# A graph network kernel whose last layers wait for the scattered rows: edge lists in 96-row transfers, later lookup codes, no barrier before the edge stage

## The chip, the core and the metric

The kernel runs on one core of a Trainium2 chip. The metric is the time of one execution on the device in microseconds (us). The core has TensorE (PE, with its weight loads shown as PEld), VectorE (DVE), ScalarE (ACT), GpSimd (POOL), and SyncE (SP), which here only issues DMAs. ACT issues DMAs too, and POOL issues the indirect ones, which gather or scatter single rows by a list of indices. Each engine works through its own instructions in order; between engines there are only semaphores.

## The reference

```
x:  100000 x 64        src, dst: 25000 edges, sorted by dst        edge_attr: 25000 x 32
# first part: normalized neighbour sum
deg  = 1 + count(src);  dinv = rsqrt(deg);  w = dinv[src] * dinv[dst]
y    = segment_sum(w * x[src], dst) + dinv^2 * x
x1   = layernorm(x + y)
# second part: messages over the edges, then a layer on every node
h    = gelu([x1[src], x1[dst], edge_attr] @ W_m1 + b_m1)
m    = gelu(h @ W_m2 + b_m2)
box  = segment_sum(m, dst)
c    = gelu([x1, box] @ W_c1 + b_c1)
out  = layernorm(x1 + (x1 + gelu(c @ W_c2 + b_c2)))
```

Only nodes that are the destination of an edge get a neighbour sum or a box. For all others both parts reduce to work on single rows.

## The kernel before

The nodes are cut into 49 chunks of 2048 (128 partitions of 16 nodes; the last chunk fills 106 partitions), the edges into 49 chunks of 4 tiles of 128. The code is written by hand, engine by engine. `each_chunk` unrolls a stage, and `c.back(k)` lets an engine work on chunk c - k in step c, so the order of instructions on an engine is that of the source. There is no scheduler. The stages are these.

1. **Start** (lines 391 to 1070). SP loads the destinations as 98 rows of 256 with their neighbours (`rwin`, lines 394 to 400). ACT loads the sources in the same form twice: `rsrc` (482) for the histogram of degrees and `rsorted` (486) for the index lists. DVE makes `rows` from them: last edge of a node, equal neighbours (1032, 1033), and in `place` the numbers for a lookup of degrees; PE transposes them into the index columns `idx`, which POOL's indirect DMAs use. If the edges are not sorted, a branch sorts them first; here it is skipped.
2. **Histogram** (721, 1025, 1026). PE counts the sources in 196 tiles.
3. **Dense layers**. For every chunk `dense` normalizes the rows as if there were no neighbours, and stores them to `x1t` in memory (544). For the first 31 chunks (`early`, NOW = 31) it then runs the two layers on PE and stores the final `out` (551). For the last 18 (`late`) it stops there and stores the rows a second time, to `x1m` (547). Four buffers `x_in` hold the chunks, and the load of a chunk (477) waits until the stores of the chunk four ahead of it in the same buffer have landed (585 to 589).
4. **Sums** (`sums_pass`). The neighbour sums by edge chunks. POOL has gathered `x[src]` and `x[dst]` since the start. The degrees are looked up on PE (824) with codes that ACT makes from rows of lookup numbers (`codes`, 534), four chunks ahead; the rows come from SP (444 to 452), which issues the next ones once the codes two steps back are made. The codes of the first two steps are made inside the dense stage, in the steps of chunks 41 and 42. The updated rows go to `x1t` by POOL's scatter (1490). ACT loads the first four late chunks from `x1m` in step 4 (617 to 622), behind a wait for the stores.
5. **Late layers** (`dense_late`). The two layers for the 18 late chunks, from `x1m`. Rows of nodes with a neighbour sum are computed here from the unchanged row, and are overwritten in stage 6.
6. **Edge stage** (`messages`). A barrier of the four engines (`r_start`, 456, 660, 866, 1327) stands in front. SP loads the edge attributes and marks (458 to 468), in buffers of the late layers. PE, ACT and DVE work backwards through the edge chunks; DVE's line 1374 writes the results to `x_all`. POOL first gathers all updated source rows (`sources_in`, 1502), once its scatter has landed, then scatters the results to `out` (`results_out`, 1511), a chunk once its result is there.

## Time and profile before

| | |
|---|---|
| median of 3 runs | 1473.85 us (1473.14 to 1475.58) |
| the profiled execution | 1476.55 us, its span 1474.9 us |
| DVE busy | 1163.6 us, 79% |
| PE busy | 1084.3 us, 74% |
| POOL busy | 1079.3 us, 73% |
| ACT busy | 882.9 us, 60% |
| chain that ended last | PE 30%, POOL 19%, issue 15%, DVE 13%, ACT 10%, DMA 10% |

A share of busy time is a mean over six stages, so it does not say what bounds one of them. "issue" in the chain is time in which an engine waited for nothing that the profile shows; POOL has 0.3 us of it between any two indirect DMAs. All times below are us from the span's start. In rows of a timeline the time in brackets is what the engine stood idle before the row, and who ended it.

### The profile page before, as it was taken

The page shows a single profiled execution, that of the slowest core. Times are in us where ns is not written, and L with a number is a line of the kernel's source. Part 1 is how long each engine was busy: PE and PEld are TensorE (multiplying, and loading weights), DVE is VectorE, ACT ScalarE, POOL GpSimd, SP SyncE. Part 2 cuts the span into 40 slices and gives each one's busy share as a digit, 9 for nine tenths or more (in the row PEclk, how much of TensorE's full clock was granted, in tenths as well). Part 3 has the DMA queues.
Part 4 walks back from the last instruction along what each step waited for, and adds up shares of the span by engine and source line. Part 5 has one row for each costly group of instructions (what it writes and reads, how often), then busy time and mean ns, then how long its engine had stood idle before and what let it go on. Part 6 is the DMA issues. An engine that isn't in the chain of part 4 may idle for free.

```text
span 1474.9 us, 25154 instructions
## 1 busy us (share of the span) xinstructions
PE 1084.3 (74%) x6947; PEld 677.9 (46%) x6947; DVE 1163.6 (79%) x3897; ACT 882.9 (60%) x1782; POOL 1079.3 (73%) x1048
## 2 busy tenths in 40 slices
PE   3993777777771112888888885788857999999970
PEld 1221344434430102887878784344433555555540
DVE  5997899999998985899999997255653777777760
ACT  1992666666661123788888885566633666666640
POOL 3887777777777777777655655777777777777775
PEclk9995999999995555999999997699987999999995
DMA  6102456555667674633333320245334332322300
GB/s 167 32 20 50 151 193 189 173 177 189 192 192 258 223 237 134 144 64 73 74 72 74 73 71 30 66 137 153 109 98 99 80 79 77 77 75 70 73 25 7
DMA packets 118957, 165.06 MB, mean 112 GB/s; under 512 B 57286, under 2 KB 74603, under 8 KB 118751
## 3 DMA queue, kind: packets, MB, share of 16 engines
q10 hardware_dynamic: 32839, 99.32, 19.6%
q1 hardware_dynamic: 53068, 34.56, 11.3%
q0 software_dynamic: 32928, 29.73, 9.3%
q8 instruction: 54, 0.88, 0.3%
q14 instruction: 68, 0.56, 0.1%
HBM read 91.89 MB, written 77.51 MB: 115 GB/s over the span
## 4 chain that ended last, share of the span: by engine, by line
PE 30%; POOL 19%; issue 15%; DVE 13%; ACT 10%; DMA 10%; ACTq 0%; POOLq 0%; DVEq 0%; SPq 0%
POOL out_dram L1511 10%; POOL x_all L1502 9%; PE ps L824 8%; PE ps L792 6%; PE ps L721 6%; DMA x_all<-x1t,idx 4%; PE ps L798 4%; PE ps L776 4%; ACT zT L534 2%; PE ps L765 2%; DVE xT L1207 2%; ACT zT L582 2%; DMA x1m<-x_in 2%; ACT outb L534 2%; DVE v_e L1249 2%
## 5 line engine op out<-in xcount | busy, mean ns | idle before, releaser
L1463 POOL DMA_INDIRECT x_all<-in_x_dram,idx x392 | 426.6, 1088 | 140.6 <-issue 119.2
L1490 POOL DMA_INDIRECT x1t<-x_all,idx x196 | 193.1, 985 | 108.0 <-issue 107.1
L1511 POOL DMA_INDIRECT out_dram<-x_all,idx x196 | 203.7, 1039 | 59.7 <-issue 58.2
L1502 POOL DMA_INDIRECT x_all<-x1t,idx x196 | 201.0, 1025 | 61.4 <-issue 52.1
L824 PE MATMUL ps<-xT,zT 128*128 128x196 f16 x1400 | 131.4, 255 | 72.9 <-ACT zT L534 72.9
L792 PE MATMUL ps<-xT,wx_d 64*96 64x512 f32 x392 | 139.2, 645 | 42.3 <-ACT cT L571 26.6
L824 PEld LDWEIGHTS ps<-xT,zT 128*128 128x128 f16 x1400 | 123.8, 100 | 76.6 <-ACT zT L534 55.2
L824 PE MATMUL ps<-xT,outb 128*128 128x196 f16 x1344 | 123.6, 252 | 5.1 <-ACT outb L534 5.1
L824 PEld LDWEIGHTS ps<-xT,outb 128*128 128x128 f16 x1344 | 116.9, 99 | 7.8 <-ACT outb L534 5.5
L534 ACT ACTIVATE zT<-cT,step_r 128x896 f16<-128x896 f16 (+2 forms) x108 | 97.7, 974 | 36.8 <-PE ps L824 19.0
L577 ACT ACTIVATE sq<-x_in 128x1024 f32<-128x1024 f32 x49 | 51.5, 1051 | 106.5 <-DVE x_in L1160 106.5
L776 PE MATMUL ps<-centre,zT 128*128 128x128 f32 x784 | 100.3, 283 | 13.8 <-DVE outb L1183 9.6
L798 PE MATMUL ps<-cT,wc 96*64 96x512 f32 x392 | 105.2, 642 | 3.6 <-ACT cT L652 3.6
L765 PE MATMUL ps<-ident,x_in 128*128 128x128 f32 x392 | 57.1, 292 | 67.9 <-ACT zT L582 38.9
L534 ACT ACTIVATE outb<-cT,step_r 128x896 f16<-128x896 f16 (+2 forms) x104 | 93.8, 972 | 21.2 <-PE ps L824 18.0
L776 PEld LDWEIGHTS ps<-centre,zT 128*128 128x128 f32 x784 | 95.7, 199 | 15.8 <-issue 15.8
L765 PEld LDWEIGHTS ps<-ident,x_in 128*128 128x128 f32 x392 | 45.7, 149 | 111.0 <-DVE x_in L1176 62.3
L792 PEld LDWEIGHTS ps<-xT,wx_d 64*96 64x96 f32 x392 | 36.9, 163 | 107.8 <-issue 100.8
L721 PE MATMUL ps<-outb 128*128 128x392 bf16 x392 | 82.8, 341 | 1.9 <-DVE outb L1026 1.6
L1358 DVE TENSOR_TENSOR_SCAN x_in<-x_in,ps 64x512 f32<-64x512 f32 x49 | 62.9, 1284 | 23.9 <-PE ps L906 21.6
L571 ACT ACTIVATE cT<-ps,bc 96x512 f32<-96x512 f32 x124 | 77.8, 678 | 2.1 <-PE ps L792 2.0
L1207 DVE SCALAR_TENSOR_TENSOR xT<-iota_cf,lcol,ps 128x196 f32<-128x196 f16 x196 | 70.2, 415 | 8.0 <-PE ps L824 8.0
(184 smaller groups left out, 2557.1 us busy)
## 6 DMA issues: line engine op xcount, KB each, us to landing
x_in<-in_x_dram ACTq DMA_DIRECT2D x48, 512.0 KB, 4.2
x1t<-x_in ACTq DMA_DIRECT2D x48, 512.0 KB, 4.7
out_dram<-outb ACTq DMA_DIRECT2D x48, 512.0 KB
x_in<-next_t SPq DMA_DIRECT2D x49, 256.0 KB, 3.4
x1m<-x_in ACTq DMA_DIRECT2D x17, 512.0 KB, 4.4
x_in<-x1m ACTq DMA_DIRECT2D x17, 512.0 KB, 4.6
x_all<-in_x_dram,idx POOLq DMA_INDIRECT x392
cT<-look_t SPq DMA_DIRECT2D x49, 128.0 KB
```

The source lines that it names most:

```text
L534: ins = act.activation(l_hot[c.slot][:, i, looked(c)], l_row[:, c.slot, looked(c)], ACT.Sign, bias=step_r[:, i:i + 1])
L721: mm = pe.matmul(hist[:, b, :], ha[slot], hb[slot][:, b * half:(b + 1) * half], start=first, stop=last)
L765: mm = pe.transpose(ps_xT[:, i, (k % 4) * P:(k % 4 + 1) * P], x_in[:, n.slot, k * P:(k + 1) * P], ident[:, :])
L776: mm = pe.matmul(ps_z[s][:, k * P:(k + 1) * P], zT[:, s, k * P:(k + 1) * P], centre[:, :], start=True, stop=True)
L792: pe.matmul(ps[0:HC, 2 + half, :], wx_d[half * D:(half + 1) * D, :], xT[half * D:(half + 1) * D, s, i * 512:(i + 1) * 512], start=True, st ...
L798: mm = pe.matmul((ps_o2 if n.late() else ps_xT)[half * D:(half + 1) * D, i, :], wc2[0:HC, :], cT[0:HC, half * FREE + i * 512:half * FREE + ...
L824: mm = pe.matmul(ps_look[unit % 3][i], l_hot[b.slot][:, g, t * P:(t + 1) * P], steps[:, g, a, :], start=g == 0 and a == 0, stop=g == LQ - ...
L1207: ins = dve.scalar_tensor_tensor(l_sel[t], iota_cf[:, 0:LC], at_col[:, tile:tile + 1], ps_look[unit % 3][i], ALU.is_equal, ALU.mult, accum ...
L1463: pool.indirect_dma_start(x_e[:, c, t, h, :], None, x, at(c, h * TPC + t)).then_inc(g_x[c % 4], 16)
L1490: pool.indirect_dma_start(x1t, at(c, 2 * TPC + t), x_e[:, c, t, 1, :], None, bounds_check=N - 1, oob_is_err=False).then_inc(q_sc[c % 4], 16)
L1502: pool.indirect_dma_start(x_e[:, k, t, 0, :], None, x1t, at(k, t)).then_inc(r_ga[n % 4], 16)
L1511: pool.indirect_dma_start(out, at(k, 3 * TPC + t), x_e[:, k, t, 0, :], None, bounds_check=N - 1, oob_is_err=False).then_inc(r_sc[n % 4], 16)
```

## The change

It has five parts.

- The destinations are loaded as 96 rows in one transfer and two single rows. The sources are loaded as 96 rows and two single ones, once: `rsorted` is gone, its place becomes a scratch (`rtm3`), and `rsrc` is kept. The clamp of the sources to the last node, which `rsorted` had by its fill, is now an instruction.
- The codes of the first two steps of the sums are made by ACT in the steps 49 and 50 of the dense stage, not 41 and 42.
- `x1m` is gone. The late layers load from `x1t`. As their rows of updated nodes are overwritten in any case, it does not matter which version they read, but the scatter must not be under way. So ACT now waits for the landing of all scatters, and loads the first four late chunks behind the sums.
- The barrier in front of the edge stage is gone. `late_then_edges` runs the last four steps of the late layers and the first of the edge stage in turns on PE, DVE and ACT. The hazards are covered by single waits in the first edge step, and SP loads the edge lists once the last late chunk is through PE.
- The edge attributes move from `sq` to `cT`.

```diff
+def late_then_edges(late, edges):
+    each_chunk(late, 4, 0, NOW)
+    for k in range(CH + 4):
+        if k < 4:
+            late(Chunk(4, (CH + k) // 4, (CH + k) % 4))
+        edges(Chunk(4, k // 4, k % 4))
...
-        rsorted = xT[0:ROWS, 1, 0:RE].bitcast(I32)
+        rtm3 = xT[0:ROWS, 1, 0:RE].bitcast(I32)
-        eattr = [sq[:, 1, i * TPC * DE:(i + 1) * TPC * DE] for i in range(4)]
+        eattr = [cT[:, i * TPC * DE:(i + 1) * TPC * DE] for i in range(4)]
...
-            sp.dma_start(rwin[1:ROWS - 2, :], bass.AP(dst.tensor, RE - 1, [[RE, ROWS - 3], [1, RE + 2]])).then_inc(s_win, 16)
             sp.wait_ge(s_edge, 3)
-            sp.dma_start(rwin[ROWS - 2:ROWS - 1, :],
-                         dst[edge - RE - 1:edge + 1].rearrange("(q e) -> q e", q=1)).then_inc(s_win, 16)
+            sp.dma_start(rwin[1:ROWS - 1, :], bass.AP(dst.tensor, RE - 1, [[RE, ROWS - 2], [1, RE + 2]])).then_inc(s_win, 16)
...
             each_chunk(rows_in, 2, 0, -AHEAD)
-            sp.wait_ge(r_start, 3)
+            sp.wait_ge(d_T, 2 * CH)
+            sp.wait_ge(d_o, CH)
...
-            act.dma_start(rsrc[0:full, :], src[0:full * RE].rearrange("(q e) -> q e", e=RE)).then_inc(s_hsrc, 16)
+            act.dma_start(rsrc[0:full - 1, :], src[0:(full - 1) * RE].rearrange("(q e) -> q e", e=RE)).then_inc(s_hsrc, 16)
+            act.dma_start(rsrc[full - 1:full, :],
+                          src[(full - 1) * RE:full * RE].rearrange("(q e) -> q e", q=1)).then_inc(s_hsrc, 16)
...
-            act.dma_start(rsorted[0:full, :], src[0:full * RE].rearrange("(q e) -> q e", e=RE)).then_inc(s_rows, 16)
-            act.wait_ge(s_rows, 32)
-            act.wait_ge(s_win, 64)
+            act.wait_ge(s_hsrc, 48)
+            act.wait_ge(s_win, 48)
...
-                if n.late():
-                    dst_ap, parts = x_chunk(n.n, x1m)
-                    act.dma_start(dst_ap, x_in[0:parts, n.slot, :]).then_inc(d_st1m[n.slot], 16)
...
                 if nxt.real() and nxt.after(4):
                     act.wait_ge(d_st1[nxt.slot], 16 * nxt.turn)
-                    if late_before(nxt.slot, nxt.n):
-                        act.wait_ge(d_st1m[nxt.slot], 16 * late_before(nxt.slot, nxt.n))
...
-                if c.n in (NOW + 10, NOW + 11):
-                    codes(Chunk(2, -AHEAD // 2, c.n - NOW - 10))
+                if c.n in (CH, CH + 1):
+                    codes(Chunk(2, -AHEAD // 2, c.n - CH))
...
-                src_ap, parts = x_chunk(n, x1m)
+                src_ap, parts = x_chunk(n, x1t)
...
-                if c.n == 4:
-                    for i in range(4):
-                        act.wait_ge(d_st1[i], 16 * ((CH - 1 - i) // 4 + 1))
-                        act.wait_ge(d_st1m[i], 16 * late_before(i, CH))
-                    for n in range(NOW, NOW + 4):
-                        load_late(n)
             each_chunk(sums_pass, 2, 5, 2 - AHEAD)
             act.sem_inc(m_start, 1)
             act.wait_ge(m_start, 3)
+            for i in range(4):
+                act.wait_ge(d_st1[i], 16 * ((CH - 1 - i) // 4 + 1))
+                act.wait_ge(q_sc[i], 64 * ((CH - 1 - i) // 4 + 1))
+            for n in range(NOW, NOW + 4):
+                load_late(n)
...
-            each_chunk(dense_late, 4, 4, NOW)
-            act.sem_inc(r_start, 1)
-            act.wait_ge(r_start, 3)
-            each_chunk(messages, 4, 4)
+            late_then_edges(dense_late, messages)
...
             dve.wait_ge(s_sorted, 1)
-            dve.wait_ge(s_rows, 32)
-            dve.tensor_copy(rows[:, 0, :], rsorted)
+            dve.tensor_scalar(rows[:, 0, :], rsrc, float(N - 1), None, ALU.min)
...
-            place(rsorted, rscol, rlook[1], 11)
+            then(dve.tensor_scalar(rtmp, rsrc, float(N - 1), None, ALU.min), s_ri, 12)
+            place(rtmp, rscol, rlook[1], 12)
```

On ACT, the end of the dense stage read as follows before: in each step the store of a finished chunk to `x1t`, that to `x1m`, the square, and the load of the next chunk (106 rows for the last one).

```order
L477 DMA x_in<-in_x_dram 106x1024
L544 DMA x1t<-x_in 128x1024
L547 DMA x1m<-x_in 128x1024
L577 ACTIVATE sq<-x_in 128x1024
L544 DMA x1t<-x_in 128x1024
L547 DMA x1m<-x_in 128x1024
L577 ACTIVATE sq<-x_in 128x1024
L544 DMA x1t<-x_in 128x1024
L547 DMA x1m<-x_in 128x1024
L544 DMA x1t<-x_in 106x1024
L547 DMA x1m<-x_in 106x1024
L534 ACTIVATE zT<-cT,step_r 128x384 x4
```

The last row is the first set of codes of the sums stage itself, the third in all. In the changed kernel the same place on ACT reads:

```order
L481 DMA x_in<-in_x_dram 106x1024
L546 DMA x1t<-x_in 128x1024
L576 ACTIVATE sq<-x_in 128x1024
L546 DMA x1t<-x_in 128x1024
L576 ACTIVATE sq<-x_in 128x1024
L546 DMA x1t<-x_in 128x1024
L536 ACTIVATE zT<-cT,step_r 128x384 x4
L546 DMA x1t<-x_in 106x1024
L536 ACTIVATE outb<-cT,step_r 128x384 x4
L536 ACTIVATE zT<-cT,step_r 128x384 x4
```

The stores to `x1m` are gone, and two sets of codes have moved in beside the last two stores. On PE, the seam between the late layers (`centre` is their last matmul) and the edge stage (it begins with the transposes of `x_all`) was this before:

```order
L792 MATMUL ps<-xT,wx_d 96x512 x4
L798 MATMUL ps<-cT,wc2 64x512 x4
L776 MATMUL ps<-centre,zT 128x128 x16
L905 MATMUL ps<-ident,x_all 128x128 x4
L906 MATMUL ps<-ident,sq 128x128
L878 MATMUL ps<-x_in,wm1 80x512
L881 MATMUL ps<-xT,wme 80x128 x4
```

And in the changed kernel, at the same seam of PE:

```order
L786 MATMUL ps<-xT,wx_d 96x512 x4
L792 MATMUL ps<-cT,wc2 64x512 x4
L770 MATMUL ps<-centre,zT 128x128 x8
L902 MATMUL ps<-ident,x_all 128x128 x4
L903 MATMUL ps<-ident,cT 128x128
L770 MATMUL ps<-centre,zT 128x128 x8
L871 MATMUL ps<-x_in,wm1 80x512
L874 MATMUL ps<-xT,wme 80x128 x4
```

The centring of the last late chunk now stands behind the first transposes of the edge stage, and so behind the wait for the edge lists.

## Rows read from the trace of the kernel before

**Rows 1.** Timeline of POOL, 895:985: start, length, instruction, idle before it and releaser.
```profile
919.47 0.98 POOL L1490 DMA_INDIRECT x1t<-x_all,idx  x1 [1.59 <-issue]
...
938.77 0.98 POOL L1490 DMA_INDIRECT x1t<-x_all,idx  x1 [0.30 <-issue]
941.69 0.99 POOL L1502 DMA_INDIRECT x_all<-x1t,idx  x1 [1.94 <-DMA x1t<-x_all,idx]
```

**Rows 2.** Waits of POOL, 941:1475: total us, times, longest.
```profile
POOL out_dram L1511 <- DVE x_all L1374: 0.3, 1, 0.3
```

**Rows 3.** Timeline of POOL, scatter of results.
```profile
1445.17 0.98 POOL L1511 DMA_INDIRECT out_dram<-x_all,idx  x1 [0.30 <-issue]
```

**Rows 4.** Timeline of DVE, edge stage, result of edge chunk 45.
```profile
1425.05 0.42 DVE L1374 TENSOR_TENSOR x_all<-ps,sm 128x256 f32<-128x256 f32 x1
```

**Rows 5.** Timeline of DVE, start.
```profile
6.12 0.42 DVE L973 TENSOR_TENSOR zT<-xT 98x256 f32<-98x256 int32 x1 [1.92 <-DMA xT<-in_dst_dram]
...
11.02 0.29 DVE L978 TENSOR_SCALAR xT<-xT 98x256 int32<-98x256 int32 x1 [4.01 <-DMA xT<-in_src_dram]
...
14.45 0.35 DVE L1017 COPY hcol<-ps 128x196 f32<-128x196 f32 x1
19.47 0.43 DVE L1032 TENSOR_TENSOR zT<-xT 98x256 f32<-98x256 int32 x1 [4.67 <-DMA xT<-in_src_dram]
```

**Rows 6.** Timeline, start, issues by SP and ACT.
```profile
0.93 0.38 SPq L394 DMA_DIRECT2D xT<-in_dst_dram  x1
...
1.76 0.58 ACTq L482 DMA_DIRECT2D xT<-in_src_dram  x1
```

**Rows 7.** Chain that ended last, 540:600: start, length, what.
```profile
542.07 6.30 DMA x1m<-x_in
...
548.43 11.71 DMA x_in<-in_x_dram
...
573.58 9.33 DMA cT<-look_s
```

**Rows 8.** Timeline of DVE, end of the dense stage.
```profile
539.21 1.22 DVE L1176 SCALAR_TENSOR_TENSOR x_in<-drstd,x_in 128x1024 f32<-128x1024 f32 x1
...
544.25 1.22 DVE L1170 TENSOR_REDUCE dsum<-sq 128x16 f32<-128x1024 f32 x1 [0.57 <-ACT sq L577]
...
560.17 1.22 DVE L1146 TENSOR_REDUCE dsum<-x_in 128x16 f32<-128x1024 f32 x1 [5.95 <-DMA x_in<-in_x_dram]
```

**Rows 9.** Timeline of ACT, same stretch and the first codes.
```profile
543.16 1.06 ACT L577 ACTIVATE sq<-x_in 128x1024 f32<-128x1024 f32 x1 [5.79 <-DVE x_in L1160]
...
567.04 0.33 ACTq L544 DMA_DIRECT2D x1t<-x_in  x1
...
570.18 0.25 ACTq L544 DMA_DIRECT2D x1t<-x_in  x1
...
571.06 2.13 ACT L534 ACTIVATE zT<-cT,step_r 128x384 f16<-128x384 f16 x4 [7.11 <-DVE x_in L1176]
...
582.93 3.84 ACT L534 ACTIVATE zT<-cT,step_r 128x896 f16<-128x896 f16 x4 [7.72 <-DMA cT<-look_s]
```

**Rows 10.** DMA issues, 430:580: KB each, median us to landing.
```profile
x1t<-x_in ACTq DMA_DIRECT2D x17, 512.0 KB, 3.5
```

**Rows 11.** Timeline of PE, an early lookup.
```profile
521.36 4.10 PE L824 MATMUL ps<-xT,outb 128*128 128x196 f16 x24 [5.15 <-ACT outb L534]
```

**Rows 12.** Timeline of PE, late layers' start and end, first edge chunk.
```profile
927.50 1.97 PE L765 MATMUL ps<-ident,x_in 128*128 128x128 f32 x8 [7.57 <-ACTq L625]
...
1084.87 1.94 PE L798 MATMUL ps<-cT,wc 96*64 96x512 f32 x8 [0.20 <-ACT cT L652]
...
1115.50 1.09 PE L905 MATMUL ps<-ident,x_all 128*128 128x128 f32 x4 [18.84 <-DMA sq<-attrs]
```

**Rows 13.** The page's DMA issues: KB each, median us to landing.
```profile
x_in<-x1m ACTq DMA_DIRECT2D x17, 512.0 KB, 4.6
```

More of the change, by code:

```diff
@@ L97, in build @@
         x1t = nc.dram_tensor("x1t", (N, D), F32).ap()
-        x1m = nc.dram_tensor("x1m", (N, D), F32).ap()
         deg_t = nc.dram_tensor("deg_t", (CH * NCH, 1), F32).ap()
@@ L288, in build @@
         d_st1 = [sem(f"d_st1_{i}") for i in range(4)]
-        d_st1m = [sem(f"d_st1m{i}") for i in range(4)]
         d_xm = [sem(f"d_xm{i}") for i in range(4)]
@@ L680, in messages @@
                     act.wait_ge(r_tm, c.n + 1)
+                    if c.n == 0:
+                        act.wait_ge(d_zT, CH)
                     if c.n >= 4:
@@ L886, in messages @@
                         pe.wait_ge(r_out, z.n - 1)
+                    else:
+                        pe.wait_ge(d_out, CH)
                     for t in range(TPC):
@@ L903, in messages @@
                         pe.wait_ge(r_et, c.n)
+                    else:
+                        pe.wait_ge(d_Ts, 2 * CH)
                     for t in range(TPC):
@@ L956, in _ @@
             dve.memset(rsrc, OFF).then_inc(s_hfill, 1)
-            dve.memset(rsorted[last, :], 0).then_inc(s_edge, 1)
             dve.memset(sort_i[0:1, 0:1], -1).then_inc(s_guard, 1)
@@ L980, in _ @@
             dve.wait_ge(s_rank, 3)
-            dve.tensor_scalar(rsrc, rsrc, 11, 4, ALU.arith_shift_right, ALU.logical_shift_left).then_inc(s_rank, 1)
+            dve.tensor_scalar(rtm3, rsrc, 11, 4, ALU.arith_shift_right, ALU.logical_shift_left).then_inc(s_rank, 1)
             dve.wait_ge(s_rank, 4)
-            dve.tensor_tensor(rows[:, 7, :], rsrc, rtm2, ALU.add).then_inc(s_hidx, 1)
+            dve.tensor_tensor(rows[:, 7, :], rtm3, rtm2, ALU.add).then_inc(s_hidx, 1)
             dve.tensor_copy(rows[:, 6, :], rtmp).then_inc(s_hidx, 1)
```

40 lines of the change are left out of this document (16 added, 24 removed).

## The prediction, made before the changed kernel had run

> **What bounds the kernel now.** The page's shares come first, then the chain of waits, then the engines' timelines at the places where the chain changes hands. The page puts GpSimd (POOL) at 73% busy, below VectorE (DVE) at 79%, which hides the point. Read by stage, POOL's indirect DMAs are the clock of the whole last third: 196 gathers of source rows and 196 scatters of results. The timeline of POOL [rows 1] shows its scatter of the updated rows waiting for the last time before 919.47 us (1.59 us idle); from there 16 scatters follow at 1.286 us each, the last one lands, and the gathers start at 941.69. From 941.69 to the last scatter POOL never waits for another engine longer than the 0.3 us that lie between its instructions anyway [rows 2]. So 941.69 to the end is 533 us of POOL alone, and nothing done in the late layers or in the edge stage can shorten it.
>
> How much the edge stage may slip is read in [rows 3, 4]. POOL needs the fourth last chunk (number 45) at 1445.17, while DVE finishes it at 1425.05 + 0.42 = 1425.5. The slack there is 19.7 us.
>
> So the forecast is one question: how much sooner does the last updated row reach POOL? Everything ahead of 919 us is a chain DVE, ScalarE (ACT), TensorE (PE), and all that follows moves with it.
>
> **The start.** DVE's timeline [rows 5] and the two queues [rows 6] tell it. DVE reads the destinations at 6.12, then idles 4.01 us until 11.02 for the first copy of the sources (issued at 1.76 in 97 rows, so 9.3 us), works to 14.80, and idles 4.67 us until 19.47 for the second copy. The change drops the second copy: the next instruction can follow the index copies, 14.45 + 0.35 + 0.04 = 14.84. That is 19.47 - 14.84 = 4.6 us. The flag's branch of GpSimd that the step also waits for is passed before that, since the index copies follow the same flag on DVE.
>
> The first copy now goes in 96 rows and one. The trace has no 96-row copy. The nearest rows bound it: 97 rows take 9.3 us, which saves nothing more; the 95-row copy of the destinations, issued at 0.93, had landed with its three small ones by 6.12, at most 5.2 us. Sources that land 5.2 us after 1.76 are there at 6.96, and DVE is not ready for them before 6.12 + 2 x 0.46 = 7.04 (two instructions on the destinations, 0.42 us and a gap each). Then the whole wait of 11.02 - 7.04 = 4.0 us goes. I take the 95-row end, since both copies have the same kilobyte rows and 95 is as near as 97. Against it stands one added clamp on DVE before the second set of lookup numbers, priced as the instruction of its form at 11.02 (0.29 us) with its gap, 0.3 us. Sum: 4.6 + 4.0 - 0.3 = **8.3 us**, with 4.3 as the low end and 9 as the high one (the destinations go in three pieces instead of four). The copy of the edge attributes (3.1 MB) now starts earlier, beside the weights' copies and the branch; the weights are needed only behind the histogram, so it is hidden unless it delays the branch.
>
> What the two ends mean can also be told by the Trainium skill, "DMA: Bandwidth & Descriptors", section "Why a DMA increments its semaphore by 16 and not by 1": the number of DMA engines of a transfer is the largest one up to 16 that divides its rows, so 97 rows would use one and 95 rows five. By that rule 96 rows use all 16, the whole sum below stays 11.8 us, and the 7.8 us that it would be at the low end are out; no row of this trace shows the engines of a transfer, and the sum does not use it.
>
> **The histogram and the dense layers** (to 554 us) keep their work. The copy x1m is stored for the last 18 chunks, but DVE, which sets the pace there, does not wait for it up to 554 us: its only gap a chunk is 0.57 us for ACT's square [rows 8]. I cost this at nothing.
>
> **The last load.** The exception is chunk 48 [rows 7 to 9]. ACT may reload a buffer when its stores have landed. The store of x1m issued at 542.07 takes 6.30 us, so the load of chunk 48 leaves at 548.43; it takes 11.71 us, and DVE idles 5.95 us until 560.17. Without x1m the load waits for the store of x1t of chunk 44 alone. DVE finishes that chunk at 539.21 + 1.22 = 540.43; the store lands in the 3.5 us median of this stretch [rows 10], 543.9, and ACT's square before the load ends at 543.16 + 1.06 = 544.22. The load leaves at 544.3, 4.1 us sooner, and with the same 11.71 us lands at 556.0. DVE wants it at 554.22, so 1.8 us of wait are left and **4.1 us** go. If the load is quicker in the lighter traffic all 5.95 go.
>
> **Lookup codes later.** Before, ACT makes the first two sets of codes some fifty us ahead, where nobody waits for ACT; now it makes them behind the stores of chunks 47 and 48 (567.04 and 570.18 before, 562.9 and 566.1 now, in the time of before without the start's shift). A set of 384 columns takes 2.13 us [rows 9]: the first ends at 565.4, and as PE's lookup of 24 matmuls took 4.10 us [rows 11], that ends at 569.5. The second codes end at 568.6, their lookup at 573.6. The third codes need the first lookup and rows that SP fetches only once the first codes are done: 569.6 to 571.7, against 571.06 to 573.19 before. So of the 4.1 us only 1.4 are left at this point: the move alone costs 2.7 us. The fourth codes end at 573.6 + 2.1 = 575.7.
>
> What follows is again a wait for rows. Before, the rows for chunk 0 are issued at 573.2, land after 9.33 us, and ACT idles 7.72 us until 582.93 [rows 7, 9]. Now they are issued at 571.7. With 9.33 us they land at 581.1, which gains 1.8; with the 3.5 us of a store they would be there before the fourth codes are finished, and the gain is limited to 582.93 - 575.7 = 7.2. The row transfers of before ran right behind the stores of x1t and x1m of the last chunk, which has 106 rows, as many as the load that took 11.71 us. The store of x1m is gone and that of x1t began 4 us sooner, so I take 7.8 us, between the two and nearer to the measured row: 579.5, a gain of **3.5 us** at codes of chunk 0. From there the lookups run at 6.7 us a chunk as before and carry it to 919 us.
>
> **Late layers and edges.** Their first loads used to be issued early in the sums; now ACT waits until the scatter has landed (941), issues four loads, and the first lands after the 4.6 us median [rows 13], at 945.6. PE starts then, not at 927.50 [rows 12], 18.1 us late. The late layers' last matmul then ends at 1084.87 + 1.94 + 18.1 = 1104.9. Before, edges began 28.7 us behind that matmul, at 1115.50, after a barrier and 18.84 us of idle PE. Now PE, DVE and ACT run the last layers and the first edges in turns and the edge lists are loaded from 1104.9 on. If nothing of the 28.7 us is hidden the edge stage is 18.1 us late; if the edges start with their lists after a 4.6 us load it is 6 us early. Both are under the slack of 19.7 us, so this costs nothing at the end. Its cover is that slack: past it each us counts in full.
>
> **Sum**, against the profiled execution of 1476.55 us (span 1474.9): 8.3 + 3.5 = 11.8 us less, 1464.8. The median of the runs, 1473.85, lies 2.7 below that execution; taken from it the forecast is **1462 us**, 0.8% faster. From what one measurement of this kernel can tell, a change under 0.2% (2.9 us) counts as none.
>
> **Rivals.**
> - *The lookups start as soon as the codes allow* (rows land in under 4 us): gain 8.3 + 7.2 = 15.5, 1458.4. For it: without x1m half of the stores are off the queues there. Against: the gathers of POOL run on. Chance 0.17.
> - *The 96-row copy is no quicker*: 4.3 + 3.5 = 7.8, 1466. Chance 0.10.
> - *The codes become a chain*: each set waits 9.33 us for rows that only the set two before releases. Third codes at 565.4 + 9.3 = 574.7 to 576.8, rows for chunk 0 then at 586.1, 3.2 us later than before: 8.3 - 3.2 = 5.1 less, 1468.7. For it: 9.33 us measured just there. Against: half of the stores that shared the queues with those rows is gone. Chance 0.13.
> - *Nothing reaches the end* (within 0.2%): the slow branch at the start and the chain together eat it, 1472. Chance 0.04.
> - *Slower*: POOL runs out of edge results. Place: chunk 45's result and its slack of 19.7 us. Past that slack each us of slip lengthens POOL's scatter, and the gain of 11.8 is used up at a slip of 19.7 + 11.8 = 31.5 us; from there the kernel is slower. The late start gives 18.1 with all of the 28.7 us kept. If in the new order PE's last centring, which now stands behind the wait for the edge lists, and the steps of DVE and ACT that need it, make PE pay its 18.84 us of idle time a second time, the slip is 36.9, 5.4 over the point: 1479.2. For it: three engines now run two stages in turns, in order. Against: the overlap should take from the 28.7 us, not add to them. Chance 0.03.
>
> **How the numbers follow.** The forecast's own case holds 0.53, from 1459.5 to 1464.5. The range of 8 in 10 takes in the quick lookups, the slow copy and most of the chain: 1457 to 1468.5. Faster by over 0.2%: 0.53 + 0.17 + 0.10 + 0.13 = 0.93; within: 0.04; slower: 0.03.
>
> **What the next profile would show.** The first instruction on equal neighbours near 10.9 us and the histogram 8 us sooner, or at 14.8 if 96 rows are slow. The idle time of DVE before chunk 48 near 2 us. The step from the last x1 chunk to ACT's first codes of 896 columns near 13.5 us, where it was 12.8. POOL's gathers starting 12 us sooner, at 930, and ending in one unbroken run. A wait of POOL for edge results in its scatter, or gathers starting where they did, would prove it wrong.

## The result, and the profile after

The changed kernel took 1456.07 us, the median of 4 runs (1453.51 to 1460.64), against 1473.49 us for the kernel before (1470.70 to 1475.58): a ratio of 0.9881, 95% interval 0.985 to 0.9913. It is faster, by 17.4 us, where 11.8 were forecast, and it lies 0.9 us below the low end of the range. Two further sets of runs, below, gave ratios of 0.9901 and 0.9899. Over all three sets the gain is some 13 to 17 us.

| | after | the forecast's point |
|---|---|---|
| median of the runs | 1456.07 us | 1462 |
| the profiled execution, its span | 1460.64 us, 1458.6 us | |
| DVE, PE, POOL, ACT busy | 1164.3, 1077.7, 1079.9, 882.2 us | |
| first instruction on equal neighbours | 9.35 us | 10.9 |
| idle of DVE ahead of the last dense chunk | 0.1 us | 1.8 |
| first gather | 925.44 us | 930 |

The engines did the same work (before: 1163.6, 1084.3, 1079.3, 882.9 us). What went is idle time, at two places above all. The start, in the timeline of DVE (start, length, instruction, idle before it and releaser), to be held against [rows 5]:

```profile
4.55 0.63 DVE L971 TENSOR_TENSOR zT<-xT 98x256 f32<-98x256 int32 x1 [0.77 <-DMA xT<-in_dst_dram]
5.55 0.28 DVE L976 TENSOR_SCALAR xT<-xT 98x256 int32<-98x256 int32 x1
...
8.97 0.35 DVE L1015 COPY hcol<-ps 128x196 f32<-128x196 f32 x1
9.35 0.43 DVE L1029 TENSOR_TENSOR zT<-xT 98x256 f32<-98x256 int32 x1
```

Both waits for sources (4.01 and 4.67 us) are gone: the second and the fourth row have no idle time before them at all. And the wait for the destinations is shorter, 0.77 in place of 1.92 us, so all begins 1.57 us sooner. That was not in the sum.

The last dense chunk, in DVE's timeline and in the chain of waits, to be held against [rows 7, 8]:

```profile
537.34 1.21 DVE L1144 TENSOR_REDUCE dsum<-x_in 128x16 f32<-128x1024 f32 x1
...
544.36 1.22 DVE L1144 TENSOR_REDUCE dsum<-x_in 128x16 f32<-128x1024 f32 x1
```

```profile
533.28 11.05 DMA x_in<-in_x_dram
...
556.94 7.40 DMA cT<-look_s
```

The load leaves at 533.28, takes 11.05 us, lands at 544.33, and DVE takes it 0.03 us later. From one x-sum (DVE's first sum over a chunk, which waits for its load) to the next are 7.02 us, where the chunks ahead of it have a pace of 6.85; in the first trace of the kernel before, DVE stood 5.95 us there. Why the load left so early is in ACT's timeline:

```profile
533.22 1.06 ACT L576 ACTIVATE sq<-x_in 128x1024 f32<-128x1024 f32 x1 [5.79 <-DVE x_in L1158]
533.28 0.28 ACTq L481 DMA_DIRECT2D x_in<-in_x_dram  x1
...
551.73 2.13 ACT L536 ACTIVATE zT<-cT,step_r 128x384 f16<-128x384 f16 x4 [3.60 <-DVE x_in L1174]
...
554.79 2.13 ACT L536 ACTIVATE outb<-cT,step_r 128x384 f16<-128x384 f16 x4 [0.93 <-DVE x_in L1174]
558.00 2.13 ACT L536 ACTIVATE zT<-cT,step_r 128x384 f16<-128x384 f16 x4 [1.08 <-PE ps L818]
564.37 2.13 ACT L536 ACTIVATE outb<-cT,step_r 128x384 f16<-128x384 f16 x4 [4.24 <-DMA cT<-look_s]
566.65 3.84 ACT L536 ACTIVATE zT<-cT,step_r 128x896 f16<-128x896 f16 x4 [0.15 <-DMA cT<-look_s]
```

The issue stands 0.06 us behind the start of a square of 1.06 us. The queue instruction is behind the square in the program, but does not wait for its end. (The store of chunk 44, which the load has to wait for, had landed at 533.17.) The rest of these rows are the lookup codes: four sets of 384 columns, one wait of 4.24 us for rows (issued at 556.94, 7.40 us on the way), and the first 896 columns at 566.65, which is 16.3 us earlier than in [rows 9].

The end of the kernel is POOL's alone, as before [rows 1, 2]. First its timeline around the last scatter of nodes and the first gather, then its waits from 925 to 1459 (us in total, times, longest):

```profile
903.19 0.98 POOL L1484 DMA_INDIRECT x1t<-x_all,idx  x1 [1.48 <-issue]
...
922.50 0.98 POOL L1484 DMA_INDIRECT x1t<-x_all,idx  x1 [0.30 <-issue]
925.44 0.99 POOL L1496 DMA_INDIRECT x_all<-x1t,idx  x1 [1.96 <-DMA x1t<-x_all,idx]
```

```profile
POOL out_dram L1505 <- DVE x_all L1369: 0.3, 1, 0.3
POOL x_all L1496 <- DVE x_all L1369: 0.3, 1, 0.3
```

The gathers start 16.25 us earlier than before, the span ends 16.3 us earlier, and there is no wait for an edge result between. The late layers and the seam, in PE's timeline, against [rows 12]:

```profile
928.49 1.94 PE L759 MATMUL ps<-ident,x_in 128*128 128x128 f32 x8 [24.85 <-issue]
...
1085.13 1.94 PE L792 MATMUL ps<-cT,wc 96*64 96x512 f32 x8 [0.20 <-ACT cT L647]
1087.00 2.05 PE L770 MATMUL ps<-centre,zT 128*128 128x128 f32 x16
1090.39 0.63 PE L902 MATMUL ps<-ident,x_all 128*128 128x128 f32 x4 [1.34 <-issue]
```

PE starts its late layers where it did (928.49, before 927.50), though it waits for the scatters, since the scatters end that much sooner. The edges begin 5.3 us behind the start of the last matmul of the late layers (L792, 1085.13), where they began 30.6 us behind it (L798, 1084.87).

### The profile page after: what moved, and what is told of

Same layout as the page of the kernel before. It is cut to its first block, busy times and chain, and to the rows that moved or that the text cites. A ratio compares the mean times of both kernels' runs of the same rounds, so it can differ in the third digit from the quotient of the medians.

```text
span 1458.6 us, 25134 instructions
## 1 busy us (share of the span) xinstructions
PE 1077.7 (74%) x6947; PEld 672.7 (46%) x6947; DVE 1164.3 (80%) x3897; ACT 882.2 (60%) x1782; POOL 1079.9 (74%) x1048
## 4 chain that ended last, share of the span: by engine, by line
PE 31%; POOL 20%; issue 15%; DVE 15%; ACT 11%; DMA 7%; POOLq 0%; DVEq 0%; SPq 0%; ACTq 0%
POOL out_dram L1505 10%; POOL x_all L1496 9%; PE ps L818 8%; PE ps L786 6%; PE ps L715 6%; DMA x_all<-x1t,idx 5%; PE ps L792 4%; PE ps L770 4%; ACT outb L536 4%; PE ps L759 2%; DVE xT L1205 2%; ACT zT L581 2%; DVE v_e L1247 2%; ACT t_e L606 1%; ACT cT L570 1%
## 5 line engine op out<-in xcount | busy, mean ns | idle before, releaser
L536 ACT ACTIVATE outb<-cT,step_r 128x896 f16<-128x896 f16 (+2 forms) x104 | 93.8, 972 | 24.8 <-PE ps L818 19.2
L792 PE MATMUL ps<-cT,wc 96*64 96x512 f32 x392 | 105.0, 641 | 3.6 <-ACT cT L647 3.6
L1310 DVE SCALAR_TENSOR_TENSOR zT<-xT,zT 128x1024 f32<-128x1024 f32 x18 | 22.1, 1226 | 77.4 <-ACT zT L651 77.4
L1168 DVE TENSOR_REDUCE dsum<-sq 128x16 f32<-128x1024 f32 x49 | 59.8, 1220 | 19.8 <-ACT sq L576 17.3
```

The source lines that it names most:

```text
L536: ins = act.activation(l_hot[c.slot][:, i, looked(c)], l_row[:, c.slot, looked(c)], ACT.Sign, bias=step_r[:, i:i + 1])
L792: mm = pe.matmul((ps_o2 if n.late() else ps_xT)[half * D:(half + 1) * D, i, :], wc2[0:HC, :], cT[0:HC, half * FREE + i * 512:half * FREE + ...
```

## The experiments

All in one table first: medians in us, the ratio to the kernel before of the same set of runs with its 95% interval, and four places in the trace (the first instruction on equal neighbours; from the x-sum of chunk 47 to that of 48; from there to the third running sum of the sums stage, which is DVE's scan over an edge chunk; from there to the end of the span). Each of the four sets had its own runs of the kernel before (medians 1471.78, 1472.18, 1470.64, 1471.91), which differ by up to 1.5 us for the same code.

| kernel | median | ratio | equal | 47 to 48 | to third sum | to the end |
|---|---|---|---|---|---|---|
| before, first trace | 1473.49 | 1 | 19.47 | 12.89 | 39.6 | 875.1 |
| before_again | 1473.96 (one run) | | 19.91 | 9.28 | 39.5 | 875.9 |
| before_third | 1471.85 (one run) | | 18.53 | 9.43 | 39.1 | 876.1 |
| after, first trace | 1456.07 | 0.9881 (0.9850 to 0.9913) | 9.35 | 7.02 | 37.9 | 876.4 |
| after_again | 1454.72 | 0.9901 (0.9882 to 0.9921) | 8.84 | 6.97 | 37.7 | 870.3 |
| after_third | 1458.64 | 0.9899 (0.9876 to 0.9922) | 8.85 | 7.03 | 37.6 | 877.3 |
| start_only | 1458.72 | 0.9903 (0.9887 to 0.9920) | 8.92 | 9.32 | 39.3 | 875.5 |
| no_copy_only | 1466.22 | 0.9960 (0.9946 to 0.9974) | 19.20 | 6.99 | 38.7 | 873.2 |
| codes_only | 1473.80 | 1.0008 (0.9990 to 1.0027) | 19.40 | 9.00 | 41.6 | 877.0 |
| old_codes | 1454.61 | 0.9880 (0.9864 to 0.9896) | 8.86 | 7.05 | 38.7 | 870.0 |
| src97 | 1462.20 | 0.9946 (0.9928 to 0.9965) | 15.11 | 7.05 | 37.6 | 872.2 |
| dst95 | 1456.77 | 0.9903 (0.9886 to 0.9921) | 8.85 | 6.98 | 38.3 | 877.8 |
| barrier_back | 1457.17 | 0.9908 (0.9889 to 0.9928) | 8.84 | 7.10 | 37.7 | 873.7 |
| split_load_before | 1469.03 | 0.9975 (0.9960 to 0.9990) | 20.01 | 6.84 | 39.0 | 873.9 |
| split106 | 1458.57 | 0.9922 (0.9897 to 0.9946) | 8.97 | 6.84 | 38.1 | 873.9 |
| split106_old_codes | 1455.53 | 0.9899 (0.9876 to 0.9923) | 8.85 | 6.85 | 34.6 | 877.6 |
| split106_old_again | 1455.22 | 0.9881 (0.9858 to 0.9903) | 8.97 | 6.85 | 34.4 | 876.2 |
| second_store_back | 1463.99 | 0.9957 (0.9942 to 0.9972) | 8.84 | 8.92 | 43.1 | 877.6 |

### The parts alone

**start_only**: the kernel before, with the 96-row copies, without `rsorted`, with the clamp.

> The kernel before with only the start of the change: both edge lists read in 96-row copies, no second copy of the sources, one more clamp. Theory: the first vector comparison (is_equal) comes about 10.1 us earlier, as in the changed kernel, nothing after it takes any of that back, and the time falls by 9.5 to 10.5 us (ratio about 0.993). Rival: part of the 10 us is given back at the last dense chunk, whose load then meets the same stores, and the time falls by 6 to 8 us. If the 8.3 us of the prediction were right after all, the time would fall by 8.3.

Measured: 1458.72 us, 13.1 us below the kernel before of that set, more than any of the three numbers. In the trace the start gives 10.5 us, and the last load has 2.4 us of idle time, against 5.95 in [rows 8]:

```profile
545.35 1.22 DVE L1140 TENSOR_REDUCE dsum<-x_in 128x16 f32<-128x1024 f32 x1 [2.40 <-DMA x_in<-in_x_dram]
```

The edit does not touch that load, so this raised the question whether the 5.95 us belong to the kernel before or to its one trace.

**no_copy_only**: the kernel before without x1m, late loads from `x1t` behind the scatters, the barrier kept.

> The kernel before with only the removal of the second copy of the late rows (x1m): late layers load from the scattered x1t after the scatters; the barrier in front of the edge stage and the early codes stay. Theory: the load of the last chunk meets no second store and lands early enough that the 5.95 us of VectorE's wait go, but the codes, still in their old place on ScalarE, hold the load of the last chunk or the square by their 7.7 us or part of it: the time falls by 5.5 to 6.5 us if nothing of it is lost, by 3.5 if the prediction's 4.1 less something was right. The edge stage starts about 13 to 18 us later against GpSimd; since it had 19.7 us of slack the time is not to show it. Rival: the edge stage becomes the last and the time falls by less than 3 us or rises.

Measured: 1466.22, 5.6 us less. The x-sum of chunk 48 follows without idle time (6.99 us). The codes in their old place did not hold the load up. DVE's instruction for the edge stage's chunk 45 began at 1430.16, 5.1 us later than before; POOL took it at 1434.84 and never waited longer than its usual 0.3 us.

**codes_only**: the kernel before, `c.n in (NOW + 10, NOW + 11)` changed to `(CH, CH + 1)`.

> The kernel before with only the first two lots of lookup codes moved behind the dense loop. Theory: with the second store still there the last load still comes late, so the codes' move by itself gives between -1 (earlier) and +1 us (later). Rival 1: the codes stood ahead of the last load's issue on ScalarE and the move alone gives 2 us or more. Rival 2: behind the dense loop they hold the first 896-column code and the move costs 3 us or more.

Measured: 1473.80 against 1471.78, no difference that can be told (interval 0.9990 to 1.0027, so up to 4 us slower is possible). In its trace the stretch to the third sum is 2.0 us longer (41.6 against 39.1 to 39.6). Its 9.00 us at the last load are no gain of the edit: two further traces of the kernel before, below, show 9.28 and 9.43 there.

The three parts add up to the whole within the spread: 13.1 and 5.6 us less and 2.0 more make 16.7 us, where the changed kernel gained 13 to 17.

**old_codes**: the changed kernel with that one condition set back.

> The changed kernel with the first two lots of codes at their old place, ten chunks into the second half of the dense loop. Theory: the changed kernel gets its time from the start (10) and the last load (6), the move of the codes being worth 0.5 us at most either way: the time is within 1 us of the changed kernel's 1456 (ratio to before 0.988 to 0.989). Rival: the move is what lets the last load leave early, and without it 3 to 8 us come back (1459 to 1464).

Measured: 1454.61, at the low end of the changed kernel's three medians (1454.72 to 1458.64). The move of the codes is not what pays.

### The start

**src97**: in the changed kernel,

```diff
-            act.dma_start(rsrc[0:full - 1, :], ...)
-            act.dma_start(rsrc[full - 1:full, :], ...)
+            act.dma_start(rsrc[0:full, :], ...)
```

> The changed kernel with the sources read in one 97-row copy and a copy of the last row, as before, but still only once. Theory: the 97-row copy lands some 9 us after its issue at 1.76 us where the 96-row copy took 2.0 us, VectorE is ready for it at about 5.5 us, so the first is_equal comes 4 to 5.5 us later (9.35 becomes 13.4 to 14.9) and the time rises by as much, to about 1460 to 1461. Rival: the slow landing before came from the second source copy that shared the queues, the single 97-row copy lands in under 4 us and nothing is lost.

Measured: 1462.20, 5.6 us above the changed kernel, whose 15 executions over three sets have the mean 1456.6 (medians 1454.7 to 1458.6). It is somewhat more than the 4 to 5.5 us expected, in the time and in the trace (15.11 us). DVE's timeline:

```profile
6.48 0.43 DVE L969 TENSOR_TENSOR zT<-xT 98x256 f32<-98x256 int32 x1 [2.71 <-DMA xT<-in_dst_dram]
...
11.30 0.29 DVE L974 TENSOR_SCALAR xT<-xT 98x256 int32<-98x256 int32 x1 [3.94 <-DMA xT<-in_src_dram]
...
15.11 0.42 DVE L1027 TENSOR_TENSOR zT<-xT 98x256 f32<-98x256 int32 x1
```

The 97-row copy is slow by itself, with no second copy beside it: issued at 1.76, it landed at 10.92, 9.2 us later, and was used at 11.30 with its last rows, where 96 rows of the same kilobyte landed 2.0 us after their issue. The Trainium skill's rule that the prediction cited ("DMA: Bandwidth & Descriptors", "Why a DMA increments its semaphore by 16 and not by 1": the largest number of engines up to 16 that divides the rows) gives one engine and sixteen; the trace agrees, 9.2 against 2.0 us. It agrees in another record as well: as the data land, the semaphore that tells of it rises once for the 97 rows (at 10.92 us), and in the changed kernel sixteen times for the 96 rows (from 3.62 to 3.80). The first row is the second finding: with the slow source copy under way the destinations come at 6.48, although they travel in the changed kernel's three pieces. It is not the block of 96 rows that is late (all of it is there at 3.34), but the single rows beside it: their semaphore rises at 5.48 and 6.35, where in the changed kernel the last rise is at 4.42.

**dst95**: the destinations back in a 95-row and a one-row piece, the sources in 96.

> The changed kernel with the destinations read as before in a 95-row copy and a one-row copy. Theory: the first is_gt moves from 4.55 back to about 6.1 us and the first is_equal by the same 1.2 to 1.6 us, which is the part of the start that the prediction held fixed; in the time that is 1 to 2 us, hard to tell from none. Rival: the destinations land at 4.5 us in either form, and the 1.6 us came from elsewhere (fewer copies in flight).

```profile
4.24 0.43 DVE L973 TENSOR_TENSOR zT<-xT 98x256 f32<-98x256 int32 x1 [0.47 <-DMA xT<-in_dst_dram]
...
8.85 0.42 DVE L1031 TENSOR_TENSOR zT<-xT 98x256 f32<-98x256 int32 x1
```

No loss, in the trace or in the time (1456.77). The rival holds: the form of the destinations' copy is worth nothing. What brings them 2.2 us sooner than in src97 is the sources' copy beside them. That it sat in front of the DMA engine that the single rows need fits the semaphores above, as only the single rows are late; no record names the engine. Of the start's 10.3 us (means of three traces, 19.30 and 9.01), src97 returns 6.1 (15.11 - 9.01), and the remaining 4.2 are what the removal of the second copy gives: the idle time before the fourth instruction of [rows 5] was 4.67, 3.78 and 4.13 us in the three traces of the kernel before.

### The last load

**split_load_before**: the kernel before, only the load of chunk 48 in two pieces.

```diff
-                act.dma_start(x_in[0:parts, c.slot, :], src_ap).then_inc(d_x[c.slot], 16)
+                for a, b in pieces(c.n):      # (0, 96), (96, 106) for the last chunk
+                    act.dma_start(x_in[a:b, c.slot, :], src_ap[a:b]).then_inc(d_x[c.slot], 16)
```

> The kernel before with nothing changed but the last chunk's load, in a 96-row and a 10-row piece instead of 106 rows. Theory: that load's 11 to 12 us become 3 to 5, VectorE no longer waits for it (9.0 to 12.9 us between the last two x-sums become 7.0), and the time falls by 2.2 to 6 us, as much as the removal of the second store gave at this place. Rival 1: both pieces stand behind the two stores of chunk 44 and 45 in the queues, and take 8 us or more all the same: no change. Rival 2: the lookup codes are next in line and the gain at the sums is under 1 us.

Measured: 0.9975 (0.9960 to 0.9990), about 3 us. Both pieces had landed 4.56 us after the issue of the first (545.54 to 550.10), where 106 rows took 11.71 [rows 7] and 11.45 to 11.52 in the two further traces; DVE did not wait:

```profile
547.85 1.21 DVE L1151 TENSOR_REDUCE dsum<-x_in 128x16 f32<-128x1024 f32 x1
554.69 1.21 DVE L1151 TENSOR_REDUCE dsum<-x_in 128x16 f32<-128x1024 f32 x1
```

So this small edit would have given the kernel before what the removal of x1m gave at this place.

**before_again** and **before_third**: the kernel before, two more traces.

> The kernel before once more, for its trace. Theory: at the last dense chunk it has two courses. In its first trace the load of each late chunk left at the same moment as the next chunk's x1t store, all three transfers were slow, and VectorE waited 12.9 us between the last two x-sums. The same code up to that point, in the kernel with only the load split, went in step (load 4.5 us ahead of the store). If the two courses are chance, one of two further traces shows about 9 us there in place of 12.9 and a time 2 to 4 us below 1476. Rival: it is 12.9 in all of them, so belongs to the kernel before, and the whole 5.95 us was there to be won.

> As for the run ahead of it: 9 us or 12.9 us between the last two x-sums.

```profile
547.61 1.21 DVE L1146 TENSOR_REDUCE dsum<-x_in 128x16 f32<-128x1024 f32 x1
556.89 1.22 DVE L1146 TENSOR_REDUCE dsum<-x_in 128x16 f32<-128x1024 f32 x1 [2.35 <-DMA x_in<-in_x_dram]
```

Both show the short wait (2.35 and 2.49 us). The 5.95 us on which the prediction stood were one course of two. In the first trace each late load left 0.38 us ahead of the next chunk's x1t store (541.22 and 541.60), the three transfers were on the way together, the stores took 5.3 and 6.3 us, and so the next load was late again. In before_again the load left 2.1 us ahead of the store (538.65 and 540.79), and the stores took 2.9 and 4.2 us. What decides between the courses stays open.

**second_store_back**: the changed kernel with the store into x1m and the wait for it, though nobody reads it.

> The changed kernel with the second store of each late chunk (into x1m) put back, and waited for as before, though nobody reads it. Theory: it costs at two places, the last load (2 to 6 us between the last two x-sums, which took 9.0 to 12.9 us in the kernels that had it and 7.0 in those without) and the source codes' row load behind the last stores (in the kernel with the codes alone moved the sums began 3.7 us later against the last x-sum): 1459 to 1464. Rival: with the codes out of the dense loop ScalarE has time to spare, the loads leave as early as in the changed kernel, and it costs under 1 us.

Measured: 1463.99, 7.4 us above the changed kernel's mean and at the top of what was expected. It shows at both places that were named: 8.92 us between the x-sums, and 43.1 us to the third sum instead of 37.7.

```profile
546.17 1.22 DVE L1152 TENSOR_REDUCE dsum<-x_in 128x16 f32<-128x1024 f32 x1 [1.99 <-DMA x_in<-in_x_dram]
```

With start_only (second store, early codes, 1458.72), old_codes (no store, early, 1454.61) and the changed kernel (no store, late, 1456.6) this makes a square, though not a clean one: start_only also keeps the barrier and the early loads of the late layers. The store costs 4.1 us with early codes (the intervals of the two ratios still touch, 0.9887 to 0.9920 and 0.9864 to 0.9896) and 7.4 with late ones. Moving the codes costs 5.3 us with the store; without it the difference, 2.0 us, is inside the spread of the changed kernel's own medians.

### Is the wait for lookup rows the next thing?

The first 896-column codes wait for a load of lookup rows (7.40 us on the way), and the last x1t store, of 106 rows, is under way beside it. **split106**: the changed kernel, the load as above and the last x1t store also in 96 and 10 rows. **split106_old_codes**: the same with the codes at their old place.

> The changed kernel with the last chunk's load and its x1t store each in a 96-row and a 10-row piece. Theory: the load is no longer late in the changed kernel, so its piece gives 0.2 us at most; but the 106-row store is on the path, since its packets keep two engines busy from 557.5 to 565.9 us, just where the source codes' row load (look_s) is transferred. With the store over in about 3 us that load takes 3 to 5 us in place of 7.4, the first 896-column codes start 2.5 to 4.4 us earlier, and the time falls by 2 to 4 us below the changed kernel's (to 1452 to 1454, ratio to before about 0.986). Rival: look_s is slow by its own size and by prev_t and look_t loads beside it, and nothing changes (1456).

> The same two splits in the changed kernel with the first codes at their old place. Theory: there look_s took 9.2 us from its issue at 556.7, so 4 to 6 us are to be had at the first 896-column code; PE's first lookups then run at the low clock as before (6.9 us for 56 of them), and of the gain 2 to 4 us remain: 1451 to 1454. Rival: as for the other, nothing changes.

The transfer did what was expected. In the changed kernel fourteen of the sixteen rises of the rows' semaphore came by 560.08, 3.1 us after the issue, and the last two at 564.18 and 564.34; the 106-row store issued ahead of them rises in two steps (566.29 and 566.43). In split106 all sixteen came within 2.9 us of the issue (556.10 to 559.01). So the two late shares were those behind the 106-row store. In ACT's timeline the first 896-column codes come 2.8 us sooner than in the first trace of the changed kernel (20.8 us behind the x-sum of chunk 48 instead of 22.3):

```profile
563.81 3.84 ACT L541 ACTIVATE zT<-cT,step_r 128x896 f16<-128x896 f16 x4 [2.64 <-DMA cT<-look_s]
```

But the third sum comes no sooner (38.0 us behind that x-sum, in the changed kernel 37.6 to 37.9), and PE's timeline says why; first the changed kernel, then split106:

```profile
566.55 4.10 PE L818 MATMUL ps<-xT,outb 128*128 128x196 f16 x24 [4.15 <-ACT outb L536]
...
571.27 4.93 PE L818 MATMUL ps<-xT,zT 128*128 128x196 f16 x56
```

```profile
567.70 7.52 PE L824 MATMUL ps<-xT,zT 128*128 128x196 f16 x56 [3.82 <-ACT zT L541]
```

The same 56 lookups take 4.93 us in the one and 7.52 in the other. The windows of PE from 566 to 576 (us, busy, granted clock, DMA share, GB/s), the changed kernel and then split106:

```profile
566.00:571.00 5.00, 4.45 (x27) 0.50 0.37 105
571.00:576.00 5.00, 5.00 (x59) 0.98 0.46 98
```

```profile
566.00:571.00 5.00, 3.30 (x21) 0.53 0.36 54
571.00:576.00 5.00, 5.00 (x47) 0.79 0.54 112
```

At 0.50 TensorE has 1.2 GHz, at 1.00 2.4 GHz. In the changed kernel a small lookup of 24 runs at the low clock right ahead of the large one, and the large one starts with the clock raised. In split106 the small ones are done sooner, PE stands idle for 3.82 us, and the large lookup itself begins at the low clock (0.53, then 0.79 as it rises). It starts 2.2 us sooner behind the x-sum (24.7 us instead of 26.9) and takes 2.6 us longer, which eats the gain. The runs gave 1458.57 (1454.03 to 1462.63), where 1452 to 1454 were expected: no gain.

With early codes the third sum did come sooner, 4.0 us ahead of after_again (the second set of the changed kernel, median 1454.72). The median was still 1455.53, where 1451 to 1454 were expected, so it was run once more, beside the changed kernel.

> The changed kernel with the codes at their old place and the last chunk's transfers in two pieces, again. Its first trace had the sums 4.0 us ahead of the changed kernel's (third running sum at 577.16 against 581.21), yet its median was not lower (1455.5 against 1454.7). Theory: GpSimd's stage of gathers took 5 us more there by chance (263 against 258 us), and over more executions it is 2 to 4 us faster than the changed kernel (1451 to 1453 against 1455). Rival: GpSimd's own pace is slower when it begins earlier, and there is no difference.

> The changed kernel again beside it: 1454.5 to 1456.5, and its first trace's 7.0 us between the last two x-sums again.

1455.22 against 1458.64 in that set, 1455.53 against 1454.72 in the one before. Over the 11 and 15 executions of the kernels in all their sets the means are 1455.1 and 1456.6: 1.5 us less, where the traces show the sums 4 to 5 us ahead. It is not shown to be faster, and both expectations missed, that of after_third too (1458.64, above its 1454.5 to 1456.5). The rest is lost in what follows (876.2 and 877.6 us from the third sum to the end, in the changed kernel 870.3 to 877.3), and whether by chance or as a consequence was not settled.

### The seam

**barrier_back**: the changed kernel with the barrier of before between late layers and edges.

> The changed kernel with the barrier between the late layers and the edge stage as before. Theory: the edge stage begins some 25 us later (its first transposes at about 1115 and its last normalized results at about 1437), which is about the slack of 24.8 us that GpSimd had at chunk 45: the time stays within 1 us of the changed kernel's. Rival 1: the slack was overestimated, GpSimd waits for the last results and the time rises by 3 to 10 us, so that the open seam was needed once the late loads were moved. Rival 2: less contention for GpSimd's transfers makes it faster by 1 us or more.

Measured: 1457.17, equal to the changed kernel's. PE's and DVE's timelines, and POOL's wait:

```profile
1111.33 1.09 PE L900 MATMUL ps<-ident,x_all 128*128 128x128 f32 x4 [18.48 <-DMA cT<-attrs]
```

```profile
1421.08 0.42 DVE L1368 TENSOR_TENSOR x_all<-ps,sm 128x256 f32<-128x256 f32 x1
```

```profile
POOL out_dram L1504 <- DVE x_all L1368: 1.2, 4, 0.3
```

The edge stage starts 20.9 us later than without the barrier, and POOL never waits longer than its usual 0.3 us. POOL takes chunk 45 at 1425.8 (15 scatters of 1.287 us ahead of its last at 1445.07), so 4.3 us of slack are left. The changed kernel has 24.8: result at 1403.92 + 0.42, POOL there at 1429.18.

```profile
1403.92 0.42 DVE L1369 TENSOR_TENSOR x_all<-ps,sm 128x256 f32<-128x256 f32 x1
```

```profile
1429.18 0.98 POOL L1505 DMA_INDIRECT out_dram<-x_all,idx  x1 [0.30 <-issue]
```

The removed barrier buys no time here, only slack.

### What the executions differ by

The kernel before spread over 1465 to 1477 us in these sets and the changed one over 1453 to 1462. The traces show three places that vary under the same code: the fifth dense chunk, 8.2 us in codes_only and dst95 and about 12.2 in most others; the last two running sums, 12.7 to 16.2 us together; and POOL's 196 gathers, 257.8 to 263.0 us. At the second, windows of the changed kernel and of no_copy_only, whose stages are 8 us later there, differ in the granted clock (columns: us, busy of PE, PEld, DVE, ACT, POOL, clock, DMA share, GB/s):

```profile
880.00:888.00 8.00, 6.02 (x44) 5.35 (x43) 5.23 (x30) 4.11 (x15) 3.93 (x4) 0.71 0.05 17
```

```profile
888.00:896.00 8.00, 3.70 (x40) 3.40 (x40) 7.00 (x43) 5.00 (x19) 4.10 (x6) 1.00 0.06 21
```

## Why the prediction was right or wrong

The direction, the places and the end of the kernel were right; the size was not. Two terms of the sum failed: the start, which was priced at 8.3 us and gave 9.5, and the lookups behind the last load, which were to cost 0.6 us and gave 1.7.

**What bounds the kernel: right.** From the first gather to the end POOL is alone, and the gain at the first gather (16.25 us) is the gain at the end (16.3).

**The start: mis-sized.** The instruction on equal neighbours was to come 8.6 us sooner and the histogram 8.3; in the mean of three traces each they came 10.3 (19.30 to 9.01) and 9.5 us sooner (the first one-hot of the columns, 29.38 to 19.84). The failing step is the line "DVE is not ready for them before 6.12 + 2 x 0.46 = 7.04". It held the arrival of the destinations fixed at 6.12, though the edit takes away the slow copy beside them. DVE's first instruction on them began at 6.12, 6.87 and 5.39 us in the three traces before and at 4.55, 4.21 and 4.15 after. src97 and dst95 show that the source copy and not the form of their own sets it: 6.48 with the 97-row source copy, 4.24 without. The choice of the 95-row end for the 96-row copy was right in its effect (no wait left), but not by its reason: that 95 rows are as near as 97 says nothing of 96, and the copy took 2.0 us, less than the 5.2 used. The clamp is priced right (0.32 us with its gap); the other 0.4 to 0.5 us between the two marks are two short instructions that took 0.2 us more each in all three traces after; why is open.

**Histogram and dense layers: right** (from the first one-hot to the x-sum of chunk 47: 517.4 us before and 517.4 after, means of three).

**The last load: mis-sized in two ways that partly cancel.** Of the 5.95 us, 4.1 were to go; all went. The load did not wait for ACT's square to end, as the prediction had it ("ACT's square before the load ends at 543.16 + 1.06 = 544.22"), but left 0.06 us behind its start, and the x1t store landed in 2.64 us and not in 3.5. Against that, the 5.95 us themselves were one trace's; the other two traces of before have 2.35 and 2.49. A stall read from a single execution was taken for the kernel's.

**Lookup codes: forecast a loss of 0.6 us against the last load's gain; measured no loss.** From the x-sum of chunk 48 to the third sum are 37.7 us after and 39.4 before, 1.7 less. The prediction followed only ACT's codes and the rows' arrival, and these came as it had them (7.40 us for the rows, used 7.8; 22.3 to 22.4 us from the x-sum of chunk 48 to the first 896-column codes, before 22.0 to 22.8). It did not follow PE's clock: the first large lookup took 7.10 us before and takes 4.93 now, with a small one right ahead of it. The rows of before and of old_codes, from PE's timelines:

```profile
586.83 7.10 PE L824 MATMUL ps<-xT,zT 128*128 128x196 f16 x56 [6.76 <-ACT zT L534]
```

```profile
569.85 6.88 PE L818 MATMUL ps<-xT,zT 128*128 128x196 f16 x56 [6.91 <-ACT zT L536]
```

So the quick lookup comes with the late codes, which put a small lookup in front of it, and only where the large one follows at once (in second_store_back PE stood idle for 4.53 us between them, and it took 7.51 us). In this stretch the missing store gives 0.7 us (38.7 in old_codes and no_copy_only) and the move 1.0 more (37.7). The time does not show the 1.0: old_codes is no slower than the changed kernel, and with the second store in place the same move costs 5.3 us.

**Late layers and edges: right that they cost nothing, and the start of the late layers was 928.49 where 933.8 followed from the forecast (945.6 less 11.8).** With the measured 16.25 us in place of the 11.8 it would have been 929.4. The slack in the changed kernel is 24.8 us.

**The sum over three traces each**: start 9.5, histogram and dense loop 0.0, last load 3.5 (10.5 to 7.0 us, of which 1.2 is the first trace's long course), sums' first steps 1.7, and from there to the end 1.1, within the variation of that stretch. Together 15.9 us with the rounding, the difference of the mean spans (1472.5 and 1456.6). Of the 4.1 us that the forecast's 11.8 lacks, 1.2 are at the start, 1.7 at the sums' first steps (for last load and codes together it had 3.5, they gave 5.2) and 1.1 behind them. Against the first trace of before alone the last load and codes gave 7.6 us, more than twice the forecast.

**The range** was 1457 to 1468.5. The measured 1456.07 lies below it. The range's low end rested on the quick lookups, without any room at the start above 9 us or for the stretch behind the sums. The rival nearest to the result is the quick lookups (1458.4), and its place is wrong: the rows still took 7.40 us, and the lookups were quick through PE's clock.

**The baseline** mattered: the profiled execution lay 2.7 us above the median, and its last load took 3.5 us longer than in the two later traces, in the very term that was being priced.

## What to carry to other kernels

When an edit removes a slow transfer, price again every transfer that was under way beside it, its neighbours on the path first. Look at the number of rows: 97 against 96 cost 6.1 us at the start here, and 106 against 96 + 10 cost the kernel before its wait for the last load. And a stall of a few microseconds behind a loop of transfers that barely keeps pace wants a second trace before it is priced.

## What the runs showed of the hardware

- A copy of 97 rows of 1 KB took 9.2 us, one of 96 rows 2.0. A load of 106 rows of 4 KB took 11.05 us, and 4.56 in two pieces of 96 and 10 rows (in split_load_before). By the Trainium skill's rule cited above ("DMA: Bandwidth & Descriptors", "Why a DMA increments its semaphore by 16 and not by 1") 106 rows use two engines; the trace agrees, 11.05 us against 4.56, and the load's semaphore rises twice when it lands, at 544.27 and 544.34.
- A slow copy on few engines delays others beside it, and only in part: with the 97-row copy under way the destinations' single rows were the late ones (used at 6.48 us, without it at 4.24), and of the lookup rows beside the 106-row store two shares of sixteen came 4.1 us behind the others.
- A DMA issue of ACT goes out 0.06 us after the start of the activation ahead of it in the program, not after its end.
- An earlier arrival can cost as much as it gives: after 3.8 us of idle PE, 56 matmuls took 7.52 us and began at a granted clock of 0.53; right behind a small group they took 4.93 us at 0.98. The 2.6 us between them ate the 2.2 us that a faster transfer had gained.
- Loads and stores that reuse a buffer fell into one of two courses under the same code, 7.24 and 6.77 us from one load's issue to the next, and the difference, 3.5 us, showed only at the last chunk.
